# A decoder layer on eight cores: later keys cleared by GpSimd instead of masked by matmuls in 14 of 16 groups of scores

## The chip, the cores and the metric

The kernel runs on the 8 cores of one Trainium2 chip. Each core takes 2 of the 16 sequences and all weights; the cores exchange nothing. The metric is the device time in microseconds of the slowest core. Five engines are named as the profile does: PE (matmuls, with PEld for its weight loads), DVE (vector), ACT (scalar functions), POOL (GpSimd) and SP (which only issues transfers).

## The reference, cut to what matters

One pre-norm decoder layer on x of 16 x 256 x 128, in three parts, each added to its input:

```python
x = x + self_attention(layernorm(x))      # 16 heads of 8, causal
x = x + cross_attention(context, layernorm(x))   # 64 context rows per sequence, one head
x = x + experts(layernorm(x))             # 8 experts 128 -> 512 -> 128, entmax gates
```

The causal part is the one that the change touches:

```python
qk = einsum('bthd,bshd->bhts', qh, kh)
qk = where(tril, qk, -inf)
attn = softmax(qk, axis=-1)
qkv = einsum('bsdh,bhts->bthd', vh, attn)
```

A second layer norm follows on qkv before its output weights. Matmuls of the kernel run on words split into a high and a low part (three products for one), for the accuracy of fp32.

## The kernel before, in words

Every engine walks its own hand-set list of steps (PE_ORDER, ACT_ORDER, DVE_ORDER, POOL_ORDER, SP_ORDER). An entry `SC.5@s+1` means step SC number 5, into PSUM bank s, after 1 filler matmul on zeros that keeps PE busy (L742). An engine never leaves its list's order: a step that waits holds back all behind it. The banks s, t and w are pairs of banks (S, T and W are their second halves), m and y are single ones. A step may write a bank only when the reader of the bank's last content has drained it. PE's fillers are in front of the step's body. `+` behind an F2 step has no effect.

The steps that matter here, for sequence b = 0 and 1:

- `QK.n`: 8 per sequence, queries and keys of a group of heads, transposed, stacked in rows (ACT high part, DVE low part at L1037).
- `MAX.n`: 6 per sequence. PE writes the mask with 2 matmuls of `causal` and `ident_bf` (L541) and adds the scores (L547); DVE reduces to the row maximum (L1046). `MT.b` transposes the maxima, DVE writes them (L1053, L1055) and SP copies them into the stacks, so that the later scores come out with the maximum already taken off.
- `SC.n`: 8 per sequence, each two strips with two heads, transposed (keys on partitions). PE first writes the mask by 2 matmuls (L564), then adds the scores by 4 matmuls (L571). ACT takes the exponential of all 768 columns into `prob` (L837), 4 pairs deep.
- `PV.n`: 2 per sequence, 32 matmuls of `prob` with the values (L590); it needs the exponentials of SC.4n to SC.4n+3. ACT copies the result (L842).
- `BT.b`: transposes back (L600); DVE divides by the sums (L1064, L1066); then the norm: statistics `S`, `R` on POOL (one power, L409), `N` on DVE (L941), `T` the transpose on PE (L503), high part on ACT and low part on DVE. `WO.b` is the output product, then again S, R, N, T (T.4, T.5), the context scores `XS.b`, `PT.b`, `XO.b`, and a third norm to T.6 and T.7.
- `LG.b`: router logits, `TH.b` the entmax threshold on POOL in some 20 tiny instructions, `GT.b` the gates transposed.
- `F1.c` and `F2.c`, c = 0 to 47: the experts in chunks of 128 hidden columns; chunks 0 to 23 and 40 to 47 have 256 tokens, 24 to 39 have 512. F1 is 3 matmuls; ACT makes the rectified h_f (L886) and, for half of the chunks, the high part h_hi (L885), for the others DVE does (`FH`, L1102); DVE makes h_lo (L1110); F2 is 3 matmuls. Four chunks are in flight.
- `w1.e`, `w2.e`: the expert weights' high part by ACT, the low part by POOL, 16 subtractions of 128x512 (L414, L420).

The mask of a score group, on PE:

```python
for j in strips:
    pe.matmul(dst[:, j % 2, 0:2 * P]..., causal[:, 0, :], ident_bf..., start=True, stop=True)
```

Of the kernel before, what the change touches and what calls it, by code (L numbers as in the profile page):

```python
# [76 lines left out]
XT.0@W+1 T.6@t LG.0@S+5 F1.0@W F1.1@t T.5@S F1.2@y F1.3@w F1.4@m XS.1@s+2 F2.0@T+6 F2.1 F1.5@y F1.6@m PT.1@s
F2.2 F1.7@W XO.1@w F2.3 F2.4@S+15 F2.5 F1.8@t F1.9@y F1.10@W+1 F2.6 GT.0@s T.7@w F1.11@m F2.7 F2.8@T+13 F1.12@s
F2.9 F1.13@t F2.10 LG.1@w F1.14@s F2.11 F1.15@t XT.1@W F1.16@s F2.12@y F2.13 F1.17@t F2.14 F1.18@s F2.15 F1.19@t
F2.16@m F2.17 F1.20@w F1.21@t F1.22@S F2.18 F2.19 F1.23@t F1.24@T F2.20@y F2.21 F1.25@t F2.22 F1.26@m F2.23  # L80
GT.1@w F2.24@m F1.27@T F2.25 F1.28@s F1.29@t F2.26 F1.30@s F2.27 F1.31@t F2.28@S F1.32@s F2.29 F1.33@t F2.30
# [6 lines left out]
w1.6 T.1 w2.4 w2.2 w2.5 w2.7 w2.3 kp.0 w1.7 w2.6 vp.0 QK.11 QK.9 QK.15 QK.12 QK.14 QK.8 QK.10 QK.13 SC.0 V.1
SC.1 SC.2 SC.3 SC.4 PV.0 SC.5 SC.6 SC.7 PV.1 ka.0 vo.0 SC.8 SC.9 SC.10 SC.11 T.2 SC.12 SC.13 SC.14 SC.15 PV.2
T.4 PV.3 XS.0 PT.0 T.3 XT.0 T.6 F1.0 T.5 F1.1 F1.2 F1.3 F1.4 XS.1 F1.5 PT.1 F1.6 F1.7 Y.0 F1.8 F1.9 F1.10 GT.0  # L90
T.7 Y.1 F1.11 F1.12 F1.13 F1.14 F1.15 F1.16 F1.17 XT.1 F1.18 Y.3 F1.19 F1.20 F1.21 F1.22 Y.4 F1.23 F1.24 F1.25
F1.26 GT.1 F1.27 F1.28 F1.29 Y.5 F1.30 F1.31 F1.32 F1.33 F1.34 F1.35 F1.36 F1.37 F1.38 F1.39 F1.40 F1.41 F1.42
# [1144 lines left out]
```

## Time and profile before

| | |
|---|---|
| median of 3 runs | 125.36 us (124.54 to 125.43) |
| the profiled execution | 125.66 us |
| span of its slowest core (core 7) | 123.9 us |
| spans of the 8 cores | 121.8 to 123.9 us |
| PE busy | 114.3 us, 92% |
| PEld busy | 84.9 us, 69% |
| DVE busy | 91.4 us, 74% |
| ACT busy | 75.4 us, 61% |
| POOL busy | 43.5 us, 35% |
| chain that ended last | PE 62%, DVE 19%, POOL 7%, DMA 4%, issue 4%, ACT 2% |

The profile is that of the slowest core. A share of busy time is an average over stages that have different limits, so the stages are read apart: the start (0 to 29 us: load, first norm, queries and keys, maxima of sequence 0), the self-attention scores (29 to 57), the norms and the cross-attention of sequence 0 (57 to 66), and the experts with sequence 1's norms woven in (66 to 121). The granted TensorE clock of core 7 is 0.86 of full speed in the first 12 us and 1.00 afterwards. Between the last instruction of the slowest core and the measured time lie 1.8 us that the span doesn't hold.

### The profile page before, as it was taken

The page shows a single profiled execution, that of the slowest core. Times are in us where ns is not written, and L with a number is a line of the kernel's source. Part 1 is how long each engine was busy: PE and PEld are TensorE (multiplying, and loading weights), DVE is VectorE, ACT ScalarE, POOL GpSimd, SP SyncE. Part 2 cuts the span into 40 slices and gives each one's busy share as a digit, 9 for nine tenths or more (in the row PEclk, how much of TensorE's full clock was granted, in tenths as well). Part 3 has the DMA queues.
Part 4 walks back from the last instruction along what each step waited for, and adds up shares of the span by engine and source line. Part 5 has one row for each costly group of instructions (what it writes and reads, how often), then busy time and mean ns, then how long its engine had stood idle before and what let it go on. Part 6 is the DMA issues. An engine that isn't in the chain of part 4 may idle for free.

```text
span 123.9 us, 2596 instructions; the slowest of 8 cores (121.8 to 123.9 us)
## 1 busy us (share of the span) xinstructions
PE 114.3 (92%) x827; PEld 84.9 (69%) x827; DVE 91.4 (74%) x251; ACT 75.4 (61%) x164; POOL 43.5 (35%) x79
## 2 busy tenths in 40 slices
...
DMA packets 4559, 7.67 MB, mean 62 GB/s; under 512 B 641, under 2 KB 3266, under 8 KB 4546
## 3 DMA queue, kind: packets, MB, share of 16 engines
...
## 4 chain that ended last, share of the span: by engine, by line
PE 62%; DVE 19%; POOL 7%; DMA 4%; issue 4%; ACT 2%; ACTq 0%; DVEq 0%
PE psum L479 7%; PE psum L483 6%; PE psum L480 6%; PE psum L719 6%; DVE negmax L1046 5%; PE psum L716 5%; PE psum L571 5%; PE psum L717 5%; PE psum L590 5%; DMA x_t<-x 4%; PE psum L564 4%; PE psum L742 3%; PE psum L547 2%; PE psum L541 2%; POOL rstd L409 2%
## 5 line engine op out<-in xcount | busy, mean ns | idle before, releaser
L886 ACT ACTIVATE h_f<-psum,par 128x256 f32<-128x256 f32 (+1 forms) x48 | 25.1, 548 | 5.2 <-PE psum L483 4.4
L1110 DVE TENSOR_TENSOR h_lo<-h_f,h_hi 128x256 fp32r<-128x256 f32 (+1 forms) x48 | 23.5, 509 | 3.2 <-ACT h_f L886 1.9
L742 PE MATMUL psum<-idle_bf 128*128 128x512 bf16 x59 | 19.9, 439 | 2.9 <-DVE idle_bf L918 1.2
L885 ACT ACTIVATE h_hi<-psum,par 128x256 fp32r<-128x256 f32 (+1 forms) x24 | 13.2, 549 | 9.7 <-PE psum L483 7.9
L837 ACT ACTIVATE prob<-psum 128x768 f32<-128x768 f32 x16 | 12.3, 812 | 9.1 <-PE psum L571 9.1
L1046 DVE TENSOR_REDUCE negmax<-psum 128x4 f32<-128x1024 f32 (+1 forms) x12 | 14.1, 1219 | 3.4 <-PE psum L547 3.4
L719 PE MATMUL psum<-h_lo,w_hi 128*128 128x256 f32 (+1 forms) x48 | 15.9, 331 | 0.7 <-DVE h_lo L1110 0.7
L479 PE MATMUL psum<-f_t,w_lo 128*128 128x256 f32 (+1 forms) x48 | 16.1, 336 | 0.0
L716 PE MATMUL psum<-h_hi,w_lo 128*128 128x256 f32 (+1 forms) x48 | 15.8, 328 | 0.3 <-ACT h_f L886 0.3
L480 PE MATMUL psum<-f_t,w_hi 128*128 128x256 f32 (+1 forms) x48 | 15.3, 318 | 0.0
L717 PE MATMUL psum<-h_hi,w_hi 128*128 128x256 f32 (+1 forms) x48 | 15.3, 318 | 0.0
L483 PE MATMUL psum<-f_t,w_hi 128*128 128x256 f32 (+1 forms) x48 | 15.3, 318 | 0.0
L409 POOL TENSOR_TENSOR rstd<-var_eps,minus_half 128x2 f32<-128x2 f32 x8 | 5.6, 698 | 26.8 <-DVE var_eps L935 26.7
L420 POOL TENSOR_TENSOR w_lo<-w_in,w_hi 128x512 fp32r<-128x512 f32 x8 | 10.0, 1262 | 7.8 <-ACT w_hi L865 7.8
L742 PEld LDWEIGHTS psum<-idle_bf 128*128 128x128 bf16 x59 | 5.8, 111 | 9.6 <-issue 3.1
L719 PEld LDWEIGHTS psum<-h_lo,w_hi 128*128 128x128 f32 x48 | 9.0, 188 | 2.5 <-DVE h_lo L1110 1.8
L414 POOL TENSOR_TENSOR w_lo<-w_in,w_hi 128x512 fp32r<-128x512 f32 x8 | 10.1, 1279 | 0.0
L716 PEld LDWEIGHTS psum<-h_hi,w_lo 128*128 128x128 f32 x48 | 9.0, 188 | 1.4 <-ACT h_f L886 0.6
L479 PEld LDWEIGHTS psum<-f_t,w_lo 128*128 128x128 f32 x48 | 9.0, 188 | 0.9
L480 PEld LDWEIGHTS psum<-f_t,w_hi 128*128 128x128 f32 x48 | 9.0, 188 | 0.8
L483 PEld LDWEIGHTS psum<-f_t,w_hi 128*128 128x128 f32 x48 | 9.0, 188 | 0.7
L717 PEld LDWEIGHTS psum<-h_hi,w_hi 128*128 128x128 f32 x48 | 9.0, 188 | 0.7
...
## 6 DMA issues: line engine op xcount, KB each, us to landing
...
```

The source lines that it names most:

```text
L479: pe.matmul(dst, w[1], m[0], start=start, stop=False)
L480: pe.matmul(dst, w[0], m[0], start=False, stop=False)
L483: return pe.matmul(dst, w[0], m[1], start=False, stop=stop)
L716: pe.matmul(dst, w2_lo[:, k, :], h_hi[:, c % HB, t], start=(fb == 0), stop=False)
L717: pe.matmul(dst, w2_hi[:, k, :], h_hi[:, c % HB, t], start=False, stop=False)
L719: last = pe.matmul(dst, w2_hi[:, k, :], h_lo[:, c % HB, t], start=False, stop=(fb == FB - 1))
L742: pe.matmul(one[b], idle_bf[:, 0:P], idle_bf[:, :], start=True, stop=True)
L837: act.activation(pair_of_heads(n), wide[BANK["SC", n]][:, :, 0:3 * P], ACT.Exp)\
L885: act.activation(h_hi[:, c % HB, t], src, ACT.Relu, bias=bias).then_inc(hhi_made[True], 1)
L886: act.activation(h_f[:, c % HB, t], src, ACT.Relu, bias=bias).then_inc(free[BANK["F1", c]], 1)
L1046: dve.tensor_reduce(negmax[:, tile, :].rearrange("p (j g) -> p j g", g=NG)[:, j:j + 2, gs], wide[BANK["MAX", n]].rearrange("p j (g s) -> p ...
L1110: dve.tensor_tensor(h_lo[:, c % HB, t], h_f[:, c % HB, t], h_hi[:, c % HB, t], ALU.subtract)\
```

## The change

In 14 of the 16 score groups PE no longer writes the mask: the first score matmul starts the accumulation itself, ACT takes exponentials of later keys too, and POOL then sets them to zero in `prob` with one affine_select over 128 partitions x 2 x 2 x 128 elements, in place (`later_keys_out`). The groups are those that stand as SC steps in POOL_ORDER: all but SC.11 and SC.14, which keep their mask matmuls. PV waits for POOL's semaphore `scores_cleared` where a group is cleared. The lists of all engines, the banks and the fillers are set anew: POOL starts the weights' low parts with `w1.3`, and `w2.5` goes to DVE; `cT.0` and `MT.0` stand earlier on DVE; 13 chunks instead of 24 have their h_hi made by DVE, the others by ACT.

```diff
 POOL_ORDER = """
-R.0 R.1 masks.0 w2.0 w1.0 w2.1 w1.5 w2.5 w1.2 w1.6 w1.7 w1.1 w1.3 w2.6 w2.3 w2.2 w2.4 w1.4 w2.7 R.2 R.4 R.3 R.6
-R.5 TH.0 R.7 TH.1
+R.0 R.1 masks.0 w1.3 w1.7 w1.0 w1.5 w1.1 w1.2 w2.4 w2.6 w2.0 w2.1 SC.1 w2.2 SC.0 SC.2 w2.3 SC.3 w2.7 w1.4 SC.4
+SC.5 SC.6 SC.7 w1.6 R.2 SC.10 SC.9 SC.8 SC.12 R.4 SC.13 SC.15 R.3 R.6 R.5 TH.0 R.7 TH.1
...
+CLEARED = [s[1] for s in POOL_STEPS if s[0] == "SC"]
...
+            def later_keys_out(n):
+
+                drained(pool, "SC", n)
+                p = pair_of_heads(n)[:, :, 0:2 * P].rearrange("p j (c t) -> p j c t", t=P)
+                pool.affine_select(out=p, in_=p, compare_op=ALU.is_ge, fill=0.0, base=0,
+                                   pattern=[[0, 2], [0, 2], [1, P]], channel_multiplier=-1).then_inc(scores_cleared, 1)
...
-                for j in strips:
-                    pe.matmul(dst[:, j % 2, 0:2 * P].rearrange("p (c t) -> p c t", t=P), causal[:, 0, :],
-                              ident_bf[:, :].unsqueeze(1).to_broadcast([P, 2, P]), start=True, stop=True)
+                bare = n in CLEARED
+                if not bare:
+                    for j in strips:
+                        pe.matmul(dst[:, j % 2, 0:2 * P].rearrange("p (c t) -> p c t", t=P), causal[:, 0, :],
+                                  ident_bf[:, :].unsqueeze(1).to_broadcast([P, 2, P]), start=True, stop=True)
...
-                                         start=False, stop=True, skip_group_check=True)
+                                         start=bare, stop=True, skip_group_check=not bare)
...
-                        drained(pe, "SC", 4 * n + 2 * v + half)
+                        m = 4 * n + 2 * v + half
+                        if m in CLEARED:
+                            pe.wait_ge(scores_cleared, place(POOL_STEPS, "SC", m))
+                        else:
+                            drained(pe, "SC", m)
```

PE's list around the scores of sequence 0 (fillers and step order are new too):

```diff
-QK.10@s QK.13@w V.1@m SC.0@t SC.1@w MAX.11@s MAX.10@t SC.2@w MAX.6@s MAX.9@t SC.3@w MAX.7@s SC.4@t PV.0@m
+QK.13@w QK.10@s V.1@m SC.0@t+1 SC.1@w MAX.11@s MAX.10@t SC.2@w MAX.6@s SC.3@w MAX.9@t MAX.8@w MAX.7@s SC.4@t
+PV.0@m SC.5@s SC.7@w SC.6@t ka.0@m MT.1@s vo.0@y PV.1@t+3 BT.0@m SC.10@t SC.8@w SC.9@s+1 SC.11@w+1 SC.12@s T.2@m
```

POOL, from the memsets of the values' table (v_t) and the context's (cp) to the threshold. Before, the subtractions of the weights stand in one row, then five powers (rstd):

```order
L398 MEMSET v_t 128x2048
L400 MEMSET v_t 128x64
L401 MEMSET cp 128x512
L420 TENSOR_TENSOR w_lo<-w_in,w_hi 128x512
L414 TENSOR_TENSOR w_lo<-w_in,w_hi 128x512
...
L414 TENSOR_TENSOR w_lo<-w_in,w_hi 128x512 x5
L420 TENSOR_TENSOR w_lo<-w_in,w_hi 128x512 x4
L414 TENSOR_TENSOR w_lo<-w_in,w_hi 128x512
L420 TENSOR_TENSOR w_lo<-w_in,w_hi 128x512
L409 TENSOR_TENSOR rstd<-var_eps,minus_half 128x2 x5
```

Now:

```order
L423 TENSOR_TENSOR w_lo<-w_in,w_hi 128x512 x6
L429 TENSOR_TENSOR w_lo<-w_in,w_hi 128x512 x4
L409 AFFINE_SELECT prob<-prob 128x2x256
L429 TENSOR_TENSOR w_lo<-w_in,w_hi 128x512
L409 AFFINE_SELECT prob<-prob 128x2x256 x2
...
L409 AFFINE_SELECT prob<-prob 128x2x256 x4
L423 TENSOR_TENSOR w_lo<-w_in,w_hi 128x512
L418 TENSOR_TENSOR rstd<-var_eps,minus_half 128x2
L409 AFFINE_SELECT prob<-prob 128x2x256 x4
L418 TENSOR_TENSOR rstd<-var_eps,minus_half 128x2
L409 AFFINE_SELECT prob<-prob 128x2x256 x2
L418 TENSOR_TENSOR rstd<-var_eps,minus_half 128x2 x3
```

Ten subtractions stand ahead of the first clear (SC.1), five more among and behind the eight clears of sequence 0; of sequence 1's six clears four stand behind the first power and two behind the second.

PE, from the first score group to MAX.10, before (L564 is the mask of a score group, L571 its scores, L541 and L547 those of a maximum):

```order
L564 MATMUL psum<-ident_bf,causal 128x256 x2
L571 MATMUL psum<-stacks 128x2x128 x2
L571 MATMUL psum<-stacks 128x128 x2
...
L541 MATMUL psum<-causal,ident_bf 128x2x128 x2
L547 MATMUL psum<-stacks 128x256 x4
```

Now (L581 are the scores, L550 and L556 the maximum, L756 a filler):

```order
L756 MATMUL psum<-idle_bf 128x512
L581 MATMUL psum<-stacks 128x2x128 x2
L581 MATMUL psum<-stacks 128x128 x2
L581 MATMUL psum<-stacks 128x2x128 x2
L581 MATMUL psum<-stacks 128x128 x2
L550 MATMUL psum<-causal,ident_bf 128x2x128 x2
L556 MATMUL psum<-stacks 128x256 x4
```

The two mask matmuls ahead of each group are gone, and one filler stands ahead of the first.

DVE, between the norm of the attention and the first residual, before:

```order
L941 TENSOR_SCALAR ln<-att,mv,rstd 128x128 x2
L999 SCALAR_TENSOR_TENSOR vo<-psum,vo 128x128
L1009 SCALAR_TENSOR_TENSOR t_t<-psum,t_t 128x256
L1073 TENSOR_TENSOR x<-x_t,psum 128x256
L929 BN_STATS st<-x 128x6 x2
```

Now:

```order
L955 TENSOR_SCALAR ln<-att,mv,rstd 128x128 x2
L1023 SCALAR_TENSOR_TENSOR t_t<-psum,t_t 128x256
L1034 TENSOR_TENSOR w_lo<-w_in,w_hi 128x512
L1087 TENSOR_TENSOR x<-x_t,psum 128x256
L943 BN_STATS st<-x 128x6 x2
```

The table's low part (vo) went behind the context maximum, and a weight's subtraction came in ahead of the residual.

## Rows read from the trace of the kernel before

**Rows 1.** Busy time by stretch, core 7: stretch, its length, engines, clock, DMA.

```profile
29.30:45.40 16.10, 16.10 (x174) 9.77 (x174) 9.15 (x11) 7.80 (x14) 9.45 (x8) 1.00 0.01 4
45.40:57.10 11.70, 11.70 (x137) 7.71 (x135) 5.45 (x21) 7.16 (x12) 1.38 (x2) 1.00 0.00 1
...
94.00:112.00 18.00, 18.00 (x81) 14.61 (x80) 15.41 (x29) 12.96 (x21) 0.00 (x0) 1.00 0.20 60
```

**Rows 2.** The chain that ended last, 30 to 34 us: start, us, what.

```profile
30.74 0.33 PE psum L541 x2
31.07 0.43 PE psum L547 x4
...
32.95 0.54 PE psum L541 x2
33.49 0.59 PE psum L547 x8
```

**Rows 3.** Timeline of PE, 29 to 57 us: start, us, what.

```profile
29.28 0.39 PE L564 MATMUL psum<-ident_bf,causal 128*128 128x256 bf16 x2
29.61 0.44 PE L571 MATMUL psum<-stacks 32*128 32x256 f32 x4
...
37.28 1.51 PE L590 MATMUL psum<-prob,v_t 128*32 128x256 f32 x32
...
44.88 0.66 PE L600 MATMUL psum<-ident,attT 128*128 128x128 f32 x4
...
54.52 1.51 PE L590 MATMUL psum<-prob,v_t 128*32 128x256 f32 x32
...
56.65 0.65 PE L600 MATMUL psum<-ident,attT 128*128 128x128 f32 x4
```

**Rows 4.** Timelines of ACT and DVE in the score stage.

```profile
46.17 2.92 ACT L837 ACTIVATE prob<-psum 128x768 f32<-128x768 f32 x4 [0.95 <-PE psum L571]
34.12 2.36 DVE L1046 TENSOR_REDUCE negmax<-psum 128x8 f32<-128x1024 f32 x2 [0.23 <-PE psum L547]
```

**Rows 5.** Timeline of POOL, 0 to 48 us.

```profile
1.17 0.29 POOL L375 TENSOR_SCALAR_AFFINE_SELECT ident<-ident 128x128 f32<-128x128 f32 x1 [0.24 <-POOL ident L373]
...
3.04 0.64 POOL L385 TENSOR_SCALAR_AFFINE_SELECT causal<-causal 128x512 bf16<-128x512 bf16 x1
...
10.60 0.55 POOL L401 MEMSET cp<- 128x512 f32 x1
18.93 1.27 POOL L420 TENSOR_TENSOR w_lo<-w_in,w_hi 128x512 fp32r<-128x512 f32 x1 [7.78 <-ACT w_hi L865]
...
37.49 1.27 POOL L420 TENSOR_TENSOR w_lo<-w_in,w_hi 128x512 fp32r<-128x512 f32 x1
47.41 0.69 POOL L409 TENSOR_TENSOR rstd<-var_eps,minus_half 128x2 f32<-128x2 f32 x1 [8.65 <-DVE var_eps L935]
```

**Rows 6.** DVE with two SBUF inputs: core 0 (two rows), then core 7.

```profile
22.96 1.36 DVE L988 TENSOR_TENSOR wo<-gwo,wo 128x128 fp32r<-128x128 f32 x1
24.14 3.82 POOL L414 TENSOR_TENSOR w_lo<-w_in,w_hi 128x512 fp32r<-128x512 f32 x3
...
24.95 0.33 DVE L988 TENSOR_TENSOR wo<-gwo,wo 128x128 fp32r<-128x128 f32 x1
...
9.99 0.68 DVE L955 TENSOR_TENSOR w<-par,w 128x512 fp32r<-128x512 f32 x1
```

**Rows 7.** The end of the kernel, PE, ACT and DVE.

```profile
118.54 0.28 PE L480 MATMUL psum<-f_t,w_hi 128*128 128x256 f32 x1
...
118.66 0.28 PE L483 MATMUL psum<-f_t,w_hi 128*128 128x256 f32 x1
...
118.98 0.48 ACT L885 ACTIVATE h_hi<-psum,par 128x256 fp32r<-128x256 f32 x1 [0.91 <-PE psum L483]
...
119.35 0.47 ACT L886 ACTIVATE h_f<-psum,par 128x256 f32<-128x256 f32 x1
...
120.33 0.38 PE L719 MATMUL psum<-h_lo,w_hi 128*128 128x256 f32 x1 [0.32 <-DVE h_lo L1110]
```

More of the change, by code:

```diff
@@ L77 @@
[L77 to L81, printed above, removed]
@@ L82 @@
-F1.34@s F2.31 F1.35@t F2.32@W F1.36@s F2.33 F1.37@T F2.34 F1.38@s F2.35 F1.39@t F1.40@s F2.36@m F2.37 F1.41@t
-F2.38 F1.42@s F2.39 F1.43@t F1.44@s F2.40@y F1.45@T F2.41 F2.42 F1.46@s F2.43 F2.44@W+1 F1.47@t F2.45 F2.46
-F2.47
+T.0@w QK.0@y+3 QK.1@t QK.3@m QK.6@s+1 QK.4@w QK.2@y QK.5@m+1 QK.7@s+1 MAX.2@t V.0@y MAX.3@s+1 T.1@m MAX.5@w
+MAX.1@t MAX.0@s+1 MAX.4@w gwo.0@y+4 kp.0@t+2 MT.0@w+2 QK.11@m QK.9@y vp.0@s QK.15@w QK.12@m QK.8@t QK.14@y
+QK.13@w QK.10@s V.1@m SC.0@t+1 SC.1@w MAX.11@s MAX.10@t SC.2@w MAX.6@s SC.3@w MAX.9@t MAX.8@w MAX.7@s SC.4@t
@@ L85 @@
+F1.20@s F1.21@W F2.16@m F2.17 F2.18 F2.19 F1.22@s F1.23@w F1.24@T F2.20@y F2.21 F1.25@t F2.22 F1.26@S F2.23
+GT.1@s F1.27@t F2.24@T F1.28@w F1.29@m F2.25 F1.30@s F2.26 F2.27 F1.31@t F1.32@s F2.28@S F1.33@w F1.34@W F2.29
+F2.30 F1.35@t F2.31 F1.36@w F2.32@W F2.33 F2.34 F1.37@m F1.38@t F1.39@T F2.35 F1.40@w+1 F2.36@m+2 F1.41@t
+F1.42@W F2.37 F2.38 F2.39 F1.43@T F2.40@y F1.44@s F1.45@t F2.41 F1.46@T F2.42 F2.43 F1.47@t F2.44@T+1 F2.45
+F2.46 F2.47
 """.split()
 ACT_ORDER = """
-wqk.0 w4.0 wr.0 T.0 QK.0 QK.6 QK.3 QK.1 QK.2 w1.1 QK.5 QK.7 QK.4 w1.2 w1.0 cT.0 V.0 w1.4 w1.3 w2.0 w1.5 w2.1
@@ L88 @@
[L88 to L92, printed above, removed]
@@ L93 @@
-F1.43 F1.44 F1.45 F1.46 F1.47
+wqk.0 w4.0 wr.0 T.0 QK.0 cT.0 QK.3 QK.1 QK.6 QK.2 QK.5 QK.7 QK.4 w1.0 V.0 w1.3 w1.7 T.1 w1.1 w1.5 w2.1 w2.0 w1.4
+w2.3 w2.2 w1.2 w2.4 w2.5 w2.7 w2.6 QK.11 kp.0 QK.9 vp.0 QK.15 QK.12 QK.8 QK.14 QK.13 QK.10 V.1 w1.6 SC.0 SC.1
+SC.2 SC.3 SC.4 PV.0 SC.5 SC.6 SC.7 ka.0 PV.1 vo.0 SC.8 SC.9 SC.10 SC.11 T.2 SC.12 SC.14 SC.13 PV.2 SC.15 T.4
+PV.3 XS.0 PT.0 T.3 XT.0 T.6 F1.0 T.5 F1.1 F1.2 F1.3 F1.4 XS.1 F1.5 PT.1 F1.6 F1.7 Y.0 F1.8 F1.9 GT.0 T.7 F1.10
+F1.11 Y.1 F1.12 F1.13 F1.14 F1.15 F1.16 F1.17 F1.18 XT.1 F1.19 F1.20 F1.21 Y.3 F1.22 F1.23 Y.4 F1.24 F1.25 GT.1
@@ L94 @@
+Y.5 F1.26 F1.27 F1.28 F1.29 F1.30 F1.31 F1.32 F1.33 F1.34 F1.35 F1.36 F1.37 F1.38 F1.39 F1.40 F1.41 F1.42 F1.43
+F1.44 F1.45 F1.46 F1.47
 """.split()
 DVE_ORDER = """
-S.0 S.1 N.0 wqk.0 T.0 w4.0 N.1 QK.0 QK.6 lok.0 QK.3 QK.1 QK.2 xwq.0 QK.7 QK.5 wr.0 QK.4 MAX.2 cT.0 MAX.3 MAX.5
-MAX.1 MAX.0 MAX.4 T.1 gwo.0 kp.0 MT.0 QK.11 QK.9 vp.0 QK.15 QK.12 QK.14 QK.8 QK.13 QK.10 MAX.11 MAX.10 MAX.6
-MAX.9 MAX.7 MAX.8 MT.1 ka.0 BT.0 S.2 N.2 vo.0 T.2 WO.0 S.4 N.4 T.4 XS.0 BT.1 S.3 PT.0 N.3 XO.0 S.6 T.3 N.6 WO.1
```

25 lines of the change are left out of this document (14 added, 11 removed).

## The prediction

> **What bounds the kernel now.** I read the busy time by stretch first [rows 1]. From 29.3 to 57.1 us PE has no free time at all: 16.10 of 16.10 and 11.70 of 11.70 us, while DVE, ACT and POOL are each below 62%. Behind them a chain of norms runs over DVE, POOL, ACT and PE in turn, with fillers on PE. From 94 to 112 PE is again busy 18.00 of 18.00. The chain of waits says the same of the first stretch: one PE step follows another [rows 2]. The timeline of PE gives the marks [rows 3]: the first mask starts at 29.28, PV.0 at 37.28, BT.0 at 44.88, PV.3 at 54.52, BT.1 at 56.65. What follows BT.1 (DVE's division, the norms) starts when BT.1 ends, so an earlier BT.1 is passed on whole, as long as sequence 0's own chain keeps up.
>
> **The price of the parts.** A group's mask takes 0.33 us of PE: its scores start at 29.61, the mask at 29.28 [rows 3]. 14 of them are 14 x 0.33 = 4.6 us. All of it was on the path, so 4.6 us is the upper bound of the gain. Scores alone take 0.37 us: the next group's mask starts at 29.98 = 29.61 + 0.44 less the overlap.
>
> The clear doesn't stand in the trace. The nearest rows are two affine_selects [rows 5]: 128 elements 0.29 us, 512 elements (of two bytes) 0.64 us. The clear has 512 elements of four bytes; the first row has that type and lies on the same line, 0.17 + 0.0009 per element. I take 0.64, with 0.62 from one to the next. Below it stands the memset of 128x512 in fp32, 0.55; above it the two-input subtraction of the same size, 1.27 (1.24 apart).
>
> **Sequence 0, walked step by step.** I take V.1's end at 29.28 as before. A maximum costs PE 0.76 us (0.33 + 0.43) or 1.13 (0.54 + 0.59) [rows 2], its reduction 1.18 on DVE and an exponential 0.73 on ACT [rows 4]. One filler, then SC.0 to 29.9 and SC.1 to 30.25. ACT has a weight's high part ahead of the first exponential, so the two end at 30.9 and 31.6. Three double banks go round, each freed by ACT or DVE: MAX.11 30.3 to 31.0, MAX.10 to 31.8, SC.2 to 32.2, MAX.6 waits for DVE and ends at 33.4, SC.3 33.8, MAX.9 34.5, MAX.8 35.4, MAX.7 36.5, SC.4 36.9. PV.0 could start at 36.9, only 0.4 us ahead of before, since MAX.8 (0.76) and a filler (0.2) now stand ahead of it and the bank of MAX.6 waits for DVE.
>
> POOL's side: ACT makes w1.3 at about 17 us instead of the w2.0 that POOL waited for until 18.93 [rows 5]. Ten subtractions of 1.24 end near 29.5 to 30, before the first exponential is there at 31.6. From then: clear, subtraction, two clears, subtraction, clear of SC.3: 31.6 + 4 x 0.62 + 2 x 1.24 = 36.6, just before PE wants it. Two subtractions more and four clears end SC.7's at 41.7: 31.6 + 8 x 0.62 + 4 x 1.24 = 41.6.
>
> PE: PV.0 to 38.4 (1.44), SC.5, SC.7 and SC.6 to 39.5, ka, MT.1, vo to 41.2, three fillers to 41.85, PV.1 to 43.3. ACT copies it (0.4), BT.0 starts at 43.8. Before it started at 44.88: **1.1 us gained** of 8 x 0.33 = 2.6. The rest is lost in front of PV.0 to the ring of banks and in 0.5 us of waiting before BT.0, which vo covered before.
>
> **Sequence 1.** BT.0 ends at 44.3, its variance stands 1.8 us later (47.41 less 45.5 before), POOL's power takes 0.7 [rows 3, 5] and DVE's norm 0.3 to the first tile. PE does SC.10, SC.8, SC.9, SC.11 (masked) by 46.9; ACT needs 4 x 0.73 from 45.1 and is now the slower one (0.73 against PE's 0.37). ACT reaches T.2 only behind SC.11's exponential, at 48.0, so WO.0 starts at 48.8. DVE has w2.5 (0.68 for 128x512 [rows 6]) in the gap before the residual. Residual and variance to 50.75, power to 51.5, T.4 at 52.25. PV.2 runs 50.35 to 51.8; its last clear (SC.8) is done at 49.2, as POOL takes SC.10, 9, 8 behind the power of 46.9. SC.15's exponential stands behind PV.2's copy and ends at 52.9, its clear at 53.55, which PV.3's second half meets. PV.3 runs 52.95 to 54.4 (before 54.52 to 55.95), XS.0 and BT.1 follow, DVE's division starts at 55.65 instead of 57.3 [rows 3]: **1.65 us gained** in all, 0.55 of it here. Six masks were 2.0 us; ACT's exponentials and the T.2, WO.0, T.4 chain take the rest.
>
> **What moves besides.** The 13 instead of 24 high parts on DVE put 11 passes on ACT. In the stretch of 94 to 112, 4 of them are added. Each is shorter than an exponential over 768 columns (0.73), so ACT goes from 12.96 to at most 15.9 of 18.00 us [rows 1]; PE stays the bound at 18.00, and the stretch neither gains nor loses. At the end F2.44 now stands behind F1.47 instead of ahead. Before, the last F1 ended at about 118.9, ACT's two passes and DVE's one brought PE's last matmul to 120.33, with PE short of work [rows 7]. One F2 (3 x 0.12 us) less ahead of it is 0.35 us. But seven of the last eight chunks have both passes on ACT, 2 x 0.37 = 0.74 us a chunk against PE's six matmuls of 0.12 [rows 7], which takes some of it back: **0.2 us gained**, between 0.4 and -0.4.
>
> The start has two edits: cT leaves the stretch in which DVE's maxima hold the chain (0.2 us), and MT.0 goes ahead of kp (0.2). Against these stands a wait that the trace shows. DVE's subtraction of gwo and wo, both in SBUF, took 0.33 us on core 7 and 1.36 on core 0, where it ended 0.18 us behind a boundary of POOL's subtractions (24.14) [rows 6]. So a DVE instruction with two SBUF inputs waits for the POOL instruction under way. On core 7 it had struck a boundary by luck; over the 8 cores it took 0.33 to 1.36. With POOL's series starting some 1.5 us earlier the phase is drawn anew: expect 0.4 us more on the slowest core, between 0 and 1.0. Start: -0.2 - 0.2 + 0.4 = 0, between -0.4 and +0.6.
>
> The same wait hits w2.5, with clears of 0.62 running beside it and the residual behind it: 0 to 0.6, I take 0.2. The other DVE instructions beside the clears (reductions, low parts, residuals) have at most one operand in SBUF; the reductions beside POOL's subtractions took 2.36 us for two, no longer than elsewhere [rows 4]. The Trainium skill (SBUF — State Buffer, "Who interferes with whom") states that a DVE instruction with two SBUF inputs and a GpSimd one that reads SBUF contend for a shared port, and that whoever comes second blocks for the other's whole instruction; the 1.36 us agree.
>
> **Sum**, against the profiled 125.66 us (span 123.9): -1.65 (attention) + 0.2 (w2.5) - 0.2 (end) + 0 (start) = -1.65, so 124.0. The median of the three runs is 0.3 lower; against it 123.7. Between them I say **123.7**. Less than 1% (1.25 us) can't be told from no change.
>
> **Rivals.**
> (a) *POOL becomes the bound.* If a clear takes longer, everything behind SC.1 is POOL's. POOL's path to the end of PV.3 is then 31.6 + 4 x 1.24 + 8c, 0.7 + 0.45 for PV.1's second half and ACT's copy, 0.5 BT.0, 1.8 variance, 0.75 power, 4c, 0.7 power, 2c, 0.7 for PV.3's second half: 42.2 + 14c. It meets the 55.95 of before at c = 0.98 us. At the upper bound of 1.24 it gives 59.6, 3.6 us later than before, on 125.4: **129.0**. For it: unlike the row of 0.64, the clear reads a source of four-byte words in two dimensions more, in place. Against: 0.29 us for 128 such elements. 10%. The Trainium skill (GPSIMD Engine Reference, "Engine selection") speaks against elementwise work on GpSimd for two-input instructions, about twice DVE's time, and calls one-input ones roughly line-rate; the clear has one input.
> (b) *The gain is lost to waits between DVE and POOL and to the new orders*: start and w2.5 at their upper ends (+0.6, +0.4) and the end's (+0.6) give **125.3**. For it: 1.36 us in the rows of core 0; and T.4's chain has no slack in my walk. 25%.
> (c) *The masks are worth all they took*: 4.6 us, and the end's 0.2: **120.6**. It needs the exponentials never to lag, against 0.73 us each beside 0.37 of PE. 7%.
>
> **Chances.** The forecast has 58%, with 122.6 to 124.6 as its own range. The range over all reaches to 121.6 below (between it and (c)) and 125.8 above ((b) and a mild (a) with c = 0.9). Faster by over 1% (below 124.1): (c) and three quarters of the forecast, and a little of (b), 53%. Within 1%: the rest of the forecast and most of (b), 33%. Slower: (a) and the tail of (b), 14%.
>
> **What would show it.** Right: clears of 0.6 to 0.7 us on POOL; PV.0 not waiting for POOL; BT.0 about 1.1 and BT.1 about 1.6 us earlier, counted from V.1's end; ACT with exponentials back to back from SC.8 on; the time from BT.1 to the last F1 unchanged. Wrong: PV waiting for POOL by more than 0.3 us, DVE's `wo` or w2.5 over 1 us on the path, or the experts' stretch changed by over 0.5 us, which my reading of PE as fully busy there excludes.

## The result and the profile after

The changed kernel takes **127.1 us** (median of 4 runs, 126.8 to 127.6) against 125.0 us for the kernel before beside it: 1.018 times as long, 95% interval 1.011 to 1.025. Forecast were 123.7 us. The ratios leave out executions in which the cores of a die were disturbed, the median times keep them, and where a kernel had too few undisturbed ones, no ratio is given.

Spans and mean granted clocks of three cores of the profiled execution (126.8 us). Before, every core had 0.986 to 1.000:

```profile
core 2: 125.1 us, clock 0.956
...
core 4: 122.0 us, clock 0.970
core 5: 120.9 us, clock 0.972
```

The page's clock by 40 slices of 3.1 us shows where core 2 lost it, in the middle of sequence 1's attention:

```profile
PEclk9999999999999985559999999999999999999998
```

Busy time by stretch, core 2: stretch, length, PE, PEld, DVE, ACT, POOL, clock, DMA. They answer to [rows 1], with single microseconds between:

```profile
29.00:45.00 16.00, 14.71 (x171) 8.92 (x171) 9.88 (x17) 9.19 (x15) 11.66 (x14) 1.00 0.02 5
45.00:57.00 12.00, 11.31 (x92) 6.48 (x92) 4.56 (x13) 4.91 (x9) 4.52 (x7) 0.57 0.00 0
94.00:112.00 18.00, 18.00 (x81) 14.65 (x80) 14.08 (x28) 14.64 (x26) 0.00 (x0) 1.00 0.25 59
...
44.00:45.00 1.00, 0.93 (x11) 0.56 (x9) 0.20 (x2) 1.00 (x2) 0.69 (x1) 1.00 0.00 0
45.00:46.00 1.00, 0.31 (x2) 0.16 (x2) 0.93 (x2) 0.84 (x2) 0.79 (x2) 0.83 0.00 0
46.00:47.00 1.00, 1.00 (x5) 0.66 (x5) 0.09 (x1) 0.50 (x2) 1.00 (x2) 0.50 0.00 0
```

At 45 us PE was busy 0.31 of a microsecond; from there to 56 us the granted clock was half (1.2 instead of 2.4 GHz). PE looks busy in that stretch because each matmul takes longer. The timeline of PE, which answers to [rows 3]:

```profile
28.17 0.46 PE L581 MATMUL psum<-stacks 32*128 32x256 f32 x8
28.57 0.39 PE L550 MATMUL psum<-causal,ident_bf 128*128 128x256 bf16 x2
...
34.99 1.51 PE L604 MATMUL psum<-prob,v_t 128*32 128x256 f32 x32
36.70 0.68 PE L581 MATMUL psum<-stacks 32*128 32x256 f32 x12 [0.20 <-DVE negmax L1060]
...
41.27 1.01 PE L614 MATMUL psum<-ident,attT 128*128 128x128 f32 x4
...
45.37 0.30 PE L512 MATMUL psum<-ident,ln 128*128 128x128 f32 x1 [0.44 <-DVE ln L955]
45.98 0.48 PE L512 MATMUL psum<-ident,ln 128*128 128x128 f32 x1 [0.32 <-DVE ln L955]
...
51.24 2.79 PE L604 MATMUL psum<-prob,v_t 128*32 128x256 f32 x32
...
57.73 0.65 PE L614 MATMUL psum<-ident,attT 128*128 128x128 f32 x4
```

PE waited 0.44 and 0.32 us ahead of T.2 for DVE's norm, and PV.2 took 2.79 instead of 1.51 us. The first row holds SC.0 and SC.1 together: with no mask between them, two groups of scores took 0.40 us (28.17 to 28.57), little more than the 0.37 of one group before, and SC.5, SC.7 and SC.6 took 0.60 (36.70 to 37.30).

The same rows on core 4, whose clock was 1.00 in this stretch (it had its half-clock stretch before, from 32 to 39 us):

```profile
48.08 0.49 PE L512 MATMUL psum<-ident,ln 128*128 128x128 f32 x2 [0.43 <-DVE ln L955]
...
51.31 1.51 PE L604 MATMUL psum<-prob,v_t 128*32 128x256 f32 x32
```

It had the wait of 0.43 us as well, kept its clock all the same, and its PV.2 took 1.51 us.

Next POOL and DVE on core 2, which answer to [rows 5, 6]:

```profile
30.43 0.64 POOL L409 TENSOR_SCALAR_AFFINE_SELECT prob<-prob 128x512 f32<-128x512 f32 x1 [2.90 <-ACT prob L851]
...
37.73 2.42 POOL L409 TENSOR_SCALAR_AFFINE_SELECT prob<-prob 128x512 f32<-128x512 f32 x4
...
45.21 1.81 POOL L409 TENSOR_SCALAR_AFFINE_SELECT prob<-prob 128x512 f32<-128x512 f32 x3 [0.37 <-ACT prob L851]
...
22.42 1.45 DVE L1002 TENSOR_TENSOR wo<-gwo,wo 128x128 fp32r<-128x128 f32 x1
...
44.88 1.05 DVE L955 TENSOR_SCALAR ln<-att,mv,rstd 128x128 f32<-128x128 f32 x2 [0.81 <-POOL rstd L418]
51.92 0.89 DVE L955 TENSOR_SCALAR ln<-x,mv,rstd 128x128 f32<-128x128 f32 x2 [0.81 <-POOL rstd L418]
...
60.99 0.60 DVE L955 TENSOR_SCALAR ln<-att,mv,rstd 128x128 f32<-128x128 f32 x2 [0.41 <-POOL rstd L418]
```

At the end PE goes from product to product; the last row has no wait, where before it had 0.32 [rows 7]:

```profile
121.52 0.28 PE L733 MATMUL psum<-h_lo,w_hi 128*128 128x256 f32 x1
```

A clear takes 0.64 us, 0.60 from one to the next. A norm of 128x128 takes 0.60 us for its two instructions where POOL is quiet; on core 2 it takes 1.05 and 0.89 where a clear (45.21; 51.84) starts while it runs. The second norm takes 0.89 on all eight cores, the first 1.05 (1.04 on core 6) on cores 1, 2, 5 and 6 only. On cores 0, 3, 4 and 7 it takes 0.60, though a clear starts 0.33 to 0.35 us behind it there too; there it is POOL that needs longer, 2.98 us for four clears where four took 2.42 above. Core 0:

```profile
43.97 0.60 DVE L955 TENSOR_SCALAR ln<-att,mv,rstd 128x128 f32<-128x128 f32 x2 [0.80 <-POOL rstd L418]
...
44.30 2.98 POOL L409 TENSOR_SCALAR_AFFINE_SELECT prob<-prob 128x512 f32<-128x512 f32 x4 [0.38 <-ACT prob L851]
```

All cores wait 0.43 or 0.44 us for the first half of the norm ahead of T.2. What the clear adds is the second wait, 0.32 us on core 2 and none on the four cores with 0.60.

**Four stages.** PE's marks repeat from core to core within 0.1 us wherever the clock is full, but for 0.4 us that the norm beside a clear makes or not, so a core's span splits into V.1's end, from there to BT.0's end, to BT.1's end, and the rest. Each cell is the median over the 8 cores of the profiled execution, each row one kernel; times are medians in us, "beside" is the kernel before in the same batch, ratios have their interval.

| kernel | V.1's end | to BT.0 | to BT.1 | rest | time | beside | ratio |
|---|---|---|---|---|---|---|---|
| before | 28.0 | 16.1 | 11.8 | 66.5 | 125.4 | | |
| changed | 27.6 | 14.2 | 15.0 | 65.8 | 127.1 | 125.0 | 1.018 (1.011 to 1.025) |
| e2 masks back | 27.5 | 17.2 | 12.9 | 65.0 | 126.1 | 125.1 | 1.011 (1.004 to 1.018) |
| e4 cleared: sequence 0 | 28.0 | 14.2 | 12.9 | 65.1 | 125.2 | 125.1 | 1.001 (0.995 to 1.006) |
| e1 filler at each cleared group | 28.2 | 17.2 | 13.1 | 65.7 | 128.4 | 125.1 | |
| e3 the same, sequence 1 alone, and T.2 | 28.0 | 14.2 | 13.7 | 65.2 | 125.6 | 125.1 | |
| e5 old orders, sequence 0 cleared | 27.9 | 17.5 | 11.8 | 66.5 | 133.5 | 125.4 | |
| e6 old orders, 14 cleared | 27.8 | 17.0 | 15.1 | 67.0 | 132.9 | 125.4 | 1.061 (1.050 to 1.072) |
| e7 old orders to BT.1, masks | 27.7 | 16.1 | 11.8 | 65.0 | 123.8 | 125.4 | 0.991 (0.986 to 0.996) |
| e8 the same, sequence 0 cleared | 27.8 | 17.5 | 11.8 | 65.3 | 133.6 | 125.4 | |
| e9 = e4 + nine fillers | 27.9 | 14.4 | 13.5 | 65.0 | 124.1 | 124.6 | 0.994 (0.990 to 0.997) |
| e10 = e4 + wo's low part late | 26.6 | 14.2 | 12.9 | 65.4 | 123.7 | 124.6 | 0.979 (0.972 to 0.987) |
| e11 = e4 + both | 26.6 | 14.4 | 13.5 | 65.0 | 122.1 | 124.6 | 0.976 (0.971 to 0.982) |
| e12 = changed + 3 fillers at T.2 | 28.2 | 14.3 | 12.4 | 65.0 | 124.4 | 124.6 | 0.992 (0.986 to 0.997) |
| e13 = e11, 14 cleared, T.2 filled | 27.1 | 14.4 | 12.8 | 65.0 | 122.2 | 125.1 | 0.974 (0.969 to 0.979) |
| e14 = e11, all masks | 26.8 | 17.4 | 13.5 | 65.0 | 125.2 | 125.1 | 1.001 (0.999 to 1.003) |
| e15 = before + wo's low part late | 28.0 | 16.1 | 11.8 | 66.5 | 125.5 | 125.1 | 0.998 (0.994 to 1.003) |

The time follows the slowest core, not these medians. In the changed kernel each core has its stretch at half clock: seven of them between 43 and 56 us, for 4 to 10 us, core 4 from 32 to 39 (its stage to BT.0 is 16.8 instead of 14.2 us, its stage to BT.1 only 12.0). Cores 0, 5 and 6 have a second one between 64 and 69.

### The profile page after: what moved, and what is told of

Read it like the earlier page. It is cut to its first block, busy times and chain, and to the rows that moved or that the text cites. A ratio compares the mean times of both kernels' runs of the same rounds, so it can differ in the third digit from the quotient of the medians.

```text
span 125.1 us, 2567 instructions; the slowest of 8 cores (120.9 to 125.1 us)
## 1 busy us (share of the span) xinstructions
PE 112.9 (90%) x803; PEld 83.7 (67%) x803; DVE 90.5 (72%) x241; ACT 79.5 (64%) x175; POOL 49.7 (40%) x92
## 4 chain that ended last, share of the span: by engine, by line
PE 49%; DVE 26%; POOL 7%; DMA 5%; ACT 5%; issue 4%; ACTq 1%; DVEq 0%
DVE negmax L1060 9%; PE psum L488 6%; PE psum L492 5%; PE psum L489 5%; DMA max_col<-rows 5%; PE psum L730 5%; PE psum L604 5%; PE psum L733 5%; PE psum L731 5%; PE psum L756 3%; DVE stacks L1051 2%; PE psum L581 2%; DVE ln L955 2%; ACT h_hi L899 2%; POOL rstd L418 2%
## 5 line engine op out<-in xcount | busy, mean ns | idle before, releaser
L900 ACT ACTIVATE h_f<-psum,par 128x256 f32<-128x256 f32 (+1 forms) x48 | 25.6, 554 | 2.8 <-PE psum L492 2.8
L1124 DVE TENSOR_TENSOR h_lo<-h_f,h_hi 128x256 fp32r<-128x256 f32 (+1 forms) x48 | 22.8, 511 | 3.2 <-ACT h_f L900 2.3
L899 ACT ACTIVATE h_hi<-psum,par 128x256 fp32r<-128x256 f32 (+1 forms) x35 | 19.3, 552 | 8.4 <-PE psum L492 3.3
L756 PE MATMUL psum<-idle_bf 128*128 128x512 bf16 x63 | 20.8, 430 | 1.9 <-DVE idle_bf L932 1.2
L488 PE MATMUL psum<-f_t,w_lo 128*128 128x256 f32 (+1 forms) x48 | 16.6, 346 | 0.1
L731 PE MATMUL psum<-h_hi,w_hi 128*128 128x256 f32 (+1 forms) x48 | 15.3, 319 | 0.0
L489 PE MATMUL psum<-f_t,w_hi 128*128 128x256 f32 (+1 forms) x48 | 15.3, 318 | 0.0
L1060 DVE TENSOR_REDUCE negmax<-psum 128x4 f32<-128x1024 f32 (+1 forms) x12 | 13.9, 1216 | 1.2 <-PE psum L556 1.2
L423 POOL TENSOR_TENSOR w_lo<-w_in,w_hi 128x512 fp32r<-128x512 f32 x8 | 10.0, 1285 | 6.3 <-ACT w_hi L874 6.3
L418 POOL TENSOR_TENSOR rstd<-var_eps,minus_half 128x2 f32<-128x2 f32 x8 | 5.6, 698 | 15.2 <-DVE var_eps L949 15.1
L756 PEld LDWEIGHTS psum<-idle_bf 128*128 128x128 bf16 x63 | 6.2, 108 | 7.9 <-issue 2.9
L409 POOL TENSOR_SCALAR_AFFINE_SELECT prob<-prob 128x512 f32<-128x512 f32 x14 | 8.8, 651 | 6.7 <-ACT prob L851 6.7
## 6 DMA issues: line engine op xcount, KB each, us to landing
w_in<-w SPq DMA_DIRECT2D x8, 512.0 KB, 11.8
```

Source lines behind the costliest of these rows:

```text
L488: pe.matmul(dst, w[1], m[0], start=start, stop=False)
L489: pe.matmul(dst, w[0], m[0], start=False, stop=False)
L731: pe.matmul(dst, w2_hi[:, k, :], h_hi[:, c % HB, t], start=False, stop=False)
L756: pe.matmul(one[b], idle_bf[:, 0:P], idle_bf[:, :], start=True, stop=True)
L899: act.activation(h_hi[:, c % HB, t], src, ACT.Relu, bias=bias).then_inc(hhi_made[True], 1)
L900: act.activation(h_f[:, c % HB, t], src, ACT.Relu, bias=bias).then_inc(free[BANK["F1", c]], 1)
```

## The experiments

**First batch: clock, orders or masks?** e1 and e3 put fillers where the masks were; e2 drops all SC steps from POOL's list, e4 those of sequence 1, so that these groups have their mask matmuls again in the new orders.

```diff
 PE_ORDER, e1 (e3: only SC.8, 9, 10, 12, 13, 15, and 3 more ahead of T.2)
-... V.1@m SC.0@t+1 SC.1@w MAX.11@s ...
+... V.1@m SC.0@t+2 SC.1@w+1 MAX.11@s ...
 POOL_ORDER, e4 (e2: none of the 14)
-SC.5 SC.6 SC.7 w1.6 R.2 SC.10 SC.9 SC.8 SC.12 R.4 SC.13 SC.15 R.3 ...
+SC.5 SC.6 SC.7 w1.6 R.2 R.4 R.3 ...
```

> The changed kernel, with one filler matmul of 0.22 us added ahead of each of the 14 score groups that lost its mask (the computation is whole). In the changed kernel's profile the granted clock is 0.50 from 46 to 55 us on the slowest core, behind a stretch (45 to 46) in which PE was busy 0.31 of 1.00 us; PV.2 took 2.79 us instead of 1.51. Theory C (the clock: the masks were work that kept PE going, and without them it falls to half for some 10 us): no long half-clock stretch, PV.2 at 1.5 us, total 127.1 - 3 = 124.0, between 123.2 and 125.0. Theory L (DVE's norm waits for the clears: 1.05 and 0.89 us instead of 0.60): the clock may be full, but the two norms stay at 1.05 and 0.9 and the total at 126.3 or above. Theory O (the new orders cost the time in the experts' stretch): 126.5 or above.

> The changed kernel's lists of steps, with the mask matmuls back in all 16 groups and no clears on POOL (the computation is whole). Theory C: clock full, total near the kernel before, 125.0 (124.3 to 126.0). Theory O (orders): 126.5 to 127.5, as slow as the changed kernel. Theory L: 125.0 as C, so this run tells only O from the two others.

> The changed kernel, with fillers only in sequence 1's part: one more ahead of each of its six cleared groups, and three ahead of T.2, where PE waited 0.44 and 0.32 us for DVE's norm (the computation is whole). Theory C: the half-clock stretch that began at T.2 on the slowest core is gone there; a stretch that begins in sequence 0's part, as on core 4 (36 to 41 us), can still come, so 123.7, between 123.0 and 125.5. Theory L: norms still 1.05 and 0.9, 126.3 or above.

> The changed kernel, with the mask matmuls back in all of sequence 1's groups: POOL clears the 8 groups of sequence 0 alone (the computation is whole). Theory C and theory L both say that the loss comes from sequence 1's part and that sequence 0's gain stays: in the changed kernel BT.0 ended 14.4 us behind V.1 against 16.3 before. Total 123.5, between 122.8 and 125.0, with clock 1.00 from 46 to 56 us and norms of 0.60 us. Theory O: 126.5.

e2 against the kernel before, with no clear in either: the new orders cost 1.1 us to BT.0, 1.1 to BT.1 (three fillers more between the two BTs, 0.66, and a wait of 0.45 ahead of PV.3), and give 1.5 back behind it. e4 against e2: sequence 0's eight clears are worth 3.0 us there, more than the 2.6 of 8 x 0.33: the masks are gone, and score groups that follow each other directly take less than 0.37 us each (0.40 for two, 0.60 for three). e4 has no half-clock stretch between 43 and 55 us on any core; its norms are back at 0.60. e1 and e3 keep the clock there too (3 fillers at T.2 and one a group: 13.7 us), but a filler of 512 columns costs about what a mask does: e1's stage to BT.0 is 17.2 us, as with masks. So clock and orders both weigh, and filling every hole loses the gain again. The times came out above what I had expected (e1 128.4 against 124.0, e3 125.6 against 123.7, e4 125.2 against 123.5): some core still lost its clock elsewhere, in e1 cores 0, 2, 5 and 7 between 65 and 72 us, in e3 cores 0 and 5 from 32 to 39.

**Second batch: are the new orders needed?** e5 and e6 have all orders, banks and fillers of the kernel before, with clears put into POOL's old list; e7 and e8 join the old lists up to BT.1 to the new ones behind it.

```diff
 POOL_ORDER, e5 and e8 (e6: six more clears behind R.2 and R.4)
-... w1.7 w1.1 w1.3 w2.6 w2.3 w2.2 w2.4 w1.4 w2.7 R.2 ...
+... w1.7 w1.1 w1.3 SC.0 w2.6 SC.1 SC.2 w2.3 SC.3 w2.2 w2.4 SC.4 SC.5 SC.6 SC.7 w1.4 w2.7 R.2 ...
```

> The orders, banks and fillers of the kernel before, with the eight groups of sequence 0 cleared by POOL (ten subtractions of weights ahead of the first clear, the others between and behind) and the masks of sequence 1 kept. Theory O (the new orders lost a part of the gain): the eight masks were 8 x 0.33 = 2.6 us of a PE that never waits, so BT.0 ends 2.6 us earlier than before (41.3 instead of 43.9 on the median core), sequence 1's part stays at 11.7 us, the median core's span falls from 122.3 to 119.7, and the time to about 122.4. Rival (the new orders were needed: in the old ones PE would wait for DVE or ACT in the place of the masks): BT.0 less than 1.3 us earlier, a time of 124 or more. Theory C (clock): if a core's PE waits long enough ahead of PV.0, that core has 6 to 8 us at half clock, loses 2 to 3 us and sets the time at 124 to 125, while the median core still shows 119.7 to 120.

> As the kernel with the old orders and eight cleared groups, but with the same 14 groups cleared as in the changed kernel, without a filler in their place. Theory C: BT.0 to T.2 is a chain over DVE, POOL and DVE of some 2.8 us, which PE covers with scores alone, 4 x 0.37 = 1.5 us and some 1.3 us of waiting; the granted clock falls to half from there on most cores for about 8 us, sequence 1's part takes 14 us or more instead of 11.7, and the time is 124.5 to 126.5, slower than with eight clears. Rival (what hurts is the new order alone): sequence 1's part shortens by 0.5 to 2 us against 11.7, and the time is 121 to 122.

> No clears and all 16 masks; up to BT.1 the orders of the kernel before, behind it those of the changed kernel (13 chunks with their high part on DVE, the experts' new order). The masks-only kernel with all the new orders took 65.1 us from BT.1's end to the end of the span against 66.5 before. Expected if the new part behind BT.1 is the gain and the new part ahead of it the loss: BT.1 ends as before (55.5 on the median core), the span is 55.5 + 65.1 = 120.6 to 120.9, 1.4 us below before, and the time 123.5. Rival (the 1.4 us come from something that the front hands over, such as w2.5 on DVE or the later BT.1): 66.5 again and 124.9.

> The sum of the two: old orders up to BT.1 with the eight groups of sequence 0 cleared, the new orders behind it. If the gains add (2.6 and 1.4 us), the median core's span is 118.3 and the time about 121.0. Theory C again: cores with a half-clock stretch ahead of PV.0 or behind BT.1 (64 to 68 us in the changed kernel) are 1 to 3 us longer and set the time at 122 to 123.5.

The theory that the old orders would do better failed. Core 0 of e5, PE's waits from 30 to 46 us:

```profile
31.62 0.60 PE L550 MATMUL psum<-causal,ident_bf 128*128 128x512 bf16 x2 [0.30 <-DVE negmax L1060]
...
41.44 0.45 PE L581 MATMUL psum<-stacks 32*128 32x256 f32 x4 [0.47 <-DVE negmax L1060]
...
43.59 0.86 PE L604 MATMUL psum<-prob,v_t 128*32 128x256 f32 x16 [0.60 <-POOL prob L409]
```

e8, with the same front, has the same median stages up to BT.1. e6 took 132.9 us where 124.5 to 126.5 were expected: every core was at half clock for some stretch between 42 and 60 us, and cores 2, 3, 4, 5 and 7 between 31 and 39 as well. In the old order PE waits for DVE's reductions and PV.1 for POOL's last clear. On the one core of e5 whose clock held, the stage to BT.0 is 15.3 us: 0.8 gained instead of 2.6. Seven of eight cores lost the clock, and in cores 1 and 6 the half-clock stretch, begun at 40 us, lasted to 57. So the new orders' 1.1 us in sequence 0 bring more than they cost: 1.9 us gained with the clears instead of 0.8. POOL's clears had one placing in the old orders; whether another would do without PV.1's wait was not tried. e7 confirms the other half: from BT.1 on the new orders are worth 1.5 us by themselves (66.5 to 65.0), whatever stands ahead.

**Third batch: fill only PE's waits, and free DVE.** e12 is the changed kernel with one edit. e9 to e11 build on e4 (the row of waits at LG.0 there was 0.50 us, and one core had half clock from 64 to 68 right behind it). The second edit takes DVE's subtraction of gwo and wo out of the stretch in which POOL subtracts: a step WL.0 behind ka.0, with a semaphore of its own for WO.

```diff
 PE_ORDER, e12: T.2@m becomes T.2@m+3
 PE_ORDER, e9 and e11
-MAX.11@s ... PV.3@s ... PT.0@S ... LG.0@S+4 ... GT.0@s
+MAX.11@s+1 ... PV.3@s+2 ... PT.0@S+3 ... LG.0@S+6 ... GT.0@s+1
 DVE_ORDER, e10, e11, e13 to e15
-MT.1 ka.0 BT.0
+MT.1 ka.0 WL.0 BT.0
```

> The changed kernel with all 14 cleared groups and one edit: three fillers ahead of T.2, in whose wait (0.44 and 0.32 us for DVE's norm, PE busy 0.31 of a microsecond) the clock fell. Theory C with that wait as its cause: the stretch of 8 to 11 us at half clock from 44 to 54 us is gone on most cores, BT.1 ends 13 to 14 us behind BT.0 instead of 16.1, the median core falls from 122.5 to 121.2 and the time from 127.1 to about 125.5. Rival (the six missing masks make PE too idle as a whole, and one wait more or less changes nothing): half clock again on most cores, 126.5 to 127.5. A second rival: the fillers only push the wait to PV.2 or T.4, where the clock falls some microseconds later, on half of the cores.

> The kernel with eight cleared groups (sequence 0), sequence 1 masked, new orders; nine fillers more, all where its PE already waits for another engine: 2 ahead of LG.0 (waits 0.50), 2 ahead of PV.3 (0.45), 3 ahead of PT.0 (0.77), 1 ahead of GT.0 (0.38), and 1 ahead of MAX.11, since MAX.10 behind it waits 0.32. Theory C (clock): one core of that kernel lay at half clock from 64 to 68 us, right behind the wait of 0.50 at LG.0; with PE busy there no such stretch is left, the median core stays at 121.0 and the slowest falls from about 123.5 to at most 121.8 (the spread that the start leaves), so the time is 122.8 to 123.6 instead of 125.2. Rival (the stretches come by chance and not from the waits): as many cores with a mean clock of 0.986 or less as before, a time of 124.5 to 125.5. The fillers themselves cost nothing by either: each is 0.22 us in a longer wait.

> The same kernel with eight cleared groups and no fillers more; DVE's subtraction of gwo and wo (two SBUF inputs, 0.29 us on one core and 1.46 on another, beside POOL's subtractions) leaves its place ahead of MT.0's copies and stands behind ka.0, where DVE waits for BT.0. Theory L (the lock is on the path of the start): cores that had 1.46 gain 1.2 us up to V.1's end, the others 0.3; the spread of the cores without half clock falls from 2.9 us (118.9 to 121.8) to about 1.7, the median core falls by 0.5 to 0.8 us to 120.3, and the time by as much or a little more, to 124.3. Rival: the maxima's transposition is not what QK.9 and the rest wait for, PE fills the time with other steps, and nothing moves (121.0, 125.2).

> Both edits together: nine fillers in waits, and the subtraction behind ka.0. If both theories hold, the median core is at 120.3, the slowest at 121 and the time 122.3 to 122.8, below the kernel before (124.7) by 1.5 to 2%. If only the clock holds 123.2; if only the lock 124.3.

Three fillers of 0.22 us settle the main question. Core 1 of e12, with all 14 clears and DVE's norm still at 1.05 us, by single microseconds (PE and its clock), and PE's rows there:

```profile
44.00:45.00 1.00, 1.00 (x11) 1.00 0.06 16
45.00:46.00 1.00, 0.82 (x6) 1.00 0.00 0
...
44.56 0.82 PE L756 MATMUL psum<-idle_bf 128*128 128x512 bf16 x3
45.22 0.27 PE L512 MATMUL psum<-ident,ln 128*128 128x128 f32 x1
45.67 0.33 PE L512 MATMUL psum<-ident,ln 128*128 128x128 f32 x1 [0.18 <-DVE ln L955]
```

No core of e12 has a half-clock stretch between 43 and 55 us; the stage to BT.1 takes 12.0 to 12.4 us on all eight, instead of 13.9 to 16.1 on the seven cores of the changed kernel that lost the clock there and 12.0 on core 4 that kept it. Both comparisons say the same: with the clock held, the cleared stage is shorter than the masked one of the same orders (12.9 in e2); it is the clock that made it long. The 12.0 belong to the cores whose norm took 0.60, the 12.4 to those with 1.05. The time falls by 2.7 us (0.4 of it are the batch's, by the kernel before beside it). Core 7 still lost its clock at 33 to 39 us and sets the time; cores 3 and 5 lost it from 24 to 28 and from 63 to 68.

The fillers of e9 did less than I expected, and cost something: 0.6 us in the stage to BT.1 and 0.2 ahead. The row shows why. The wait of 0.45 ahead of PV.3 is still there, and the fillers stand behind it:

```profile
50.99 0.60 PE L756 MATMUL psum<-idle_bf 128*128 128x512 bf16 x2 [0.45 <-ACT prob L851]
51.53 1.51 PE L604 MATMUL psum<-prob,v_t 128*32 128x256 f32 x32
```

A filler writes the bank of its step, here s, which SC.15 had: it waits for the same exponential as PV.3. The wait for MAX.10 is for a bank too, and the filler put ahead of MAX.11 is 0.2 us more work. The ones at LG.0, PT.0 and GT.0, whose banks were free, cost nothing (rest 65.0 us). Still, between 12 and 120 us no core of e9 has a half-clock stretch.

e10 shows the start. In e4 the subtraction took 1.43 to 1.46 us on five cores and 0.29 on three; behind ka.0 it takes 0.43 to 0.50, and V.1's end comes 1.3 us earlier (26.6 against e9's 27.9; my 0.5 to 0.8 was too low). e10 still has cores at half clock (its core 1: 32 to 39 us, 123.4), e11 has none between 12 and 118 us, and its eight spans lie within 1.2 us:

```profile
core 0: 120.3 us, clock 0.996
...
core 7: 119.1 us, clock 0.998
```

**Fourth batch: what the clears are worth with clock and start held.** e13 and e14 are e11 with 14 clears (and T.2's three fillers) and with none; e15 is the kernel before with the late subtraction.

> All 14 groups cleared as in the changed kernel, with the twelve fillers in waits (3 ahead of T.2, 2 of LG.0, 2 of PV.3, 3 of PT.0, 1 of GT.0, 1 of MAX.11) and the subtraction of gwo and wo behind ka.0. Against the kernel with eight clears and the same edits (median core 119.6, 122.06 us) only sequence 1's six masks are gone. If the six clears are worth what the prediction gave them (0.55 us) once the clock holds: BT.0's end to BT.1's end 12.4 instead of 13.0 us (12.4 is what the kernel with three fillers ahead of T.2 alone showed), median core 119.0, time 121.5. Rival: that stretch is the chain of norms, into which the clears bring waits (DVE's norm 1.05 instead of 0.60 us), and now and then a core loses its clock: 122.0 to 123.5.

> The same two edits (nine fillers in waits, the subtraction behind ka.0) with all 16 masks and no clear. What the eight clears of sequence 0 are worth when the clock holds: 8 x 0.33 = 2.6 us by the rows, so the median core is at 119.6 + 2.6 = 122.2 and the time 124.6. Rival: most of the 2.4% came from the two edits and not from the clears: 123 or less.

> The kernel before (all masks, old orders) with one edit: the subtraction of gwo and wo behind ka.0. In its profile that subtraction took 0.33 to 1.36 us over the eight cores. If it lies on the path of the start there as well, the cores gain 0.3 to 1.3 us, the median core falls from 122.3 to about 121.6 and the time from 124.6 to 124.0. Rival: the old order has the table kp's steps between it and the maxima's copies, so nothing moves (124.6).

e14 against e11: the eight clears of sequence 0 are worth 3.0 us of the stage and 3.1 of the time (125.2 and 122.1); without them the new orders and the two edits together bring nothing against the kernel before (1.001). The six of sequence 1, with T.2's fillers, shorten their stage by 0.7 us (13.5 to 12.8), in which the norm took 1.05 us on seven of eight cores, but no gain in time is shown (ratios of 0.974 and 0.976, whose intervals overlap). In e15 nothing moved: 28.0 us at V.1's end as before. On four of e15's cores PE waits ahead of its next product for the maxima's copies, `nm`, instead (1.10 us on core 4, the same step that waited 0.73 for `wo` on core 0 before), on the other four it doesn't. Why the new orders pass the saving on and the old ones don't was not pursued.

## Why the prediction was wrong, step by step

- **The price of a clear** (0.64, 0.62 apart) held: 0.64 and 0.60. POOL never became the bound in the new orders; rival (a) is out.
- **Sequence 0's walk** was too pessimistic. Counted from where it starts, the first step behind V.1, PV.0 started after 7.1 us instead of 7.6 and BT.0 ended after 14.4 instead of 15.0 (16.3 before): 1.9 us gained where I said 1.1. The walk gave every group of scores the 0.37 us that it takes between masks. Without masks SC.0 and SC.1 took 0.40 together, and SC.4's matmuls started among those of MAX.7, the two in 1.13 us where the walk had 1.5. The ring of banks held PE up less than I had it: MAX.6 didn't wait.
- **Sequence 1's walk is the step that failed.** It gave 11.35 us from BT.0's end to BT.1's and took 2.4 GHz for granted throughout. By its own marks the norm's first half was there at 47.1 and PE at 47.3 (46.9 and one more group), so it had no wait at T.2, and it priced PE's idle time elsewhere at its own length. Measured were 16.1 us on the slowest core. PE waited 0.43 or 0.44 us ahead of T.2 on all eight cores, and on seven the clock fell to half, in that wait or within some 2 us behind it. Where the clock held, the same lists took 12.0 us (core 4), and with three fillers in the wait all cores take 12.0 to 12.4 (e12), so 3.7 to 4.1 of the 4.7 us too many are the clock. The rest is size: core 4 started WO.0 4.6 us behind BT.0's end (walk 4.5), PV.2 6.3 (6.05) and ended BT.1 after 12.0, and a norm of 1.05 us adds 0.4. None of the rivals held the clock, so the range had no room for it. The Trainium skill (TensorE: Matmul & The Clock Gate, "Part 1: The HAM clock gate") says that a monitor sets the array's clock by how busy PE has been recently; the fall behind core 2's 0.31 of a microsecond, and its absence with fillers, agree. Asked of this change, that rule would have made "PE waits instead of masking" a rival on the slow side.
- **DVE's norm beside a clear.** The prediction held DVE's other instructions safe because they have at most one SBUF operand. The norm is one of these, and it went from 0.60 to 1.05 on four cores and to 0.89 on all; on the other four the first clear waited for the norm instead. The section that I had cited (the Trainium skill, SBUF — State Buffer, "Who interferes with whom") also names copy, cast and `tensor_scalar` among the instructions that can take the shared pair of ports; the rows agree. It costs 0.4 us of the stage (12.4 against 12.0 in e12). The clock doesn't need it to fall: on cores 0, 3 and 7 the norm took 0.60 and PE had the wait of 0.43 alone, and they too ran at half clock for 7 us.
- **w2.5** (a wait of 0 to 0.6, taken as 0.2) took 0.68 to 1.04 us on the cores, 0 to 0.36 of it waiting: within its bounds.
- **The start** (0, between -0.4 and +0.6): V.1's end came at 27.6 instead of 28.0 on the median core. The long subtraction, 1.45 to 1.47 us on four of eight cores, was as feared and on the path of the new orders: V.1's end came at 28.0 to 28.3 on these four and at 26.7 to 27.1 on the others, and taking the subtraction away gave 0.7 us (e2 to e14) and 1.3 (e9 to e10).
- **Behind BT.1** I had 0 for the experts and -0.2 for the end; 1.5 us is what the new orders give (e7). I read only 94 to 112 us, where PE is full, and passed over three waits of the kernel before, core 7:

```profile
76.64 0.41 PE L503 MATMUL psum<-ident,gate_r 128*128 128x128 f32 x2 [1.05 <-DVE gate_r L1146]
88.19 0.38 PE L719 MATMUL psum<-h_lo,w_hi 128*128 128x256 f32 x1 [0.41 <-DVE h_lo L1110]
93.31 0.51 PE L716 MATMUL psum<-h_hi,w_lo 128*128 128x512 f32 x1 [0.31 <-ACT h_f L886]
```

  With 0.32 at the end [rows 7] these are 2.1 us. Core 1 of the changed kernel has 0.37 of them left, core 1 of e7 and of e11 none. The changed kernel's core 2 still had 0.72 and 0.63, and its rest was 66.7.
- **The sum.** For the median core: -0.4, -1.9, +3.2, -0.7. For the slowest core it is worse: core 2 has the long subtraction ahead (28.0), the longest stretch at half clock (16.1) and the longest rest (66.7) in one. The mechanism that I forecast, masks off PE's path, is real and in sequence 0 larger than I said (3.0 us for its eight masks, 1.9 with the new order's cost); it was outweighed by one that I had not listed.
